# Row maxima, tile additions and gate products of a two-layer attention kernel put into other places of their batch

## What was changed

The maxima of a batch are dealt out anew over the places of the two batches before it. In the first layer 8 (before: 11) are made in the batch just ahead and 13 (before: 10) in the one before that; in the second layer 13 and 8 (before: 14 and 7). `first` and the new `second` are lists for the first two batches. GpSimd's tiles of half 1 are now 1 to 5 (before: 2, 4, 6, 8, 10), VectorE's are 6 to 11. The gate products move from places 5, 8, 11, 14 to 8, 11, 14, 16, the first output rows from 17 to 18.

```diff
-ADDED_BY_POOL = (2, 4, 6, 8, 10)
+ADDED_BY_POOL = (1, 2, 3, 4, 5)
-OUT_AT = ((8, 10, 14), (17, 20, 22))
-GATE_AT, GATE_BANKS = (5, 8, 11, 14), ((1, 5), (7, 5), (1, 5), (7, 5))
+OUT_AT = ((8, 10, 14), (18, 20, 22))
+GATE_AT, GATE_BANKS = (8, 11, 14, 16), ((1, 5), (7, 5), (1, 5), (7, 5))
...
+        self.second = self.scheduled(second, self.beside_banks, 2)
...
-        if isinstance(s, int) and s == 0:
-            return self.first
+        if s < 2:
+            return (self.first, self.second)[s]
         return self.beside[sum(exists(s, ahead) for ahead in (1, 2))]
...
-BESIDE0 = spread("K", 2, (4, 6, 8)) + spread("V", 1, (11, 13, 15)) + [(17, "R", 0, 1), (18, "S", 0, 1)] \
-    + spread("M", 2, evenly(14, 23, 10))
+BESIDE0 = spread("K", 2, (4, 6, 8)) + spread("V", 1, (11, 13, 15)) + [(17, "R", 0, 1), (18, "S", 0, 1)]
 L0 = Layer(0, 96, 32, (7,), [],
-           BESIDE0 + spread("M", 1, placed(1, 0, 1, 1, 1, 1, 1, 1, 1, 1, 1, 1), 10),
-           BESIDE0 + spread("M", 1, placed(2, 2, 2, 2, 2, 1, 1, 2, 1, 2, 1, 2, 1)))
-BESIDE1 = spread("C", 2, (8, 9, 11)) + spread("T", 2, (14, 16, 18)) + [(20, "R", 0, 1), (21, "S", 0, 1)] + spread("M", 2, evenly(17, 23, 7))
+           BESIDE0 + spread("M", 1, placed(1, 0, 1, 1, 0, 1, 1, 1, 1, 1), 13) + spread("M", 2, evenly(11, 23, 13)),
+           BESIDE0 + spread("M", 1, placed(2, 2, 2, 1, 2, 1, 2, 1, 2, 1, 2, 1, 2)) + spread("M", 2, evenly(14, 23, 6)),
+           BESIDE0 + spread("M", 1, placed(2, 0, 1, 1, 1, 1, 2, 1, 2, 1, 2, 1), 6) + spread("M", 2, evenly(12, 23, 13)))
+BESIDE1 = spread("C", 2, (8, 9, 11)) + spread("T", 2, (14, 16, 18)) + [(20, "R", 0, 1), (21, "S", 0, 1)] + spread("M", 2, evenly(16, 23, 8))
+AHEAD1 = placed(1, 1, 1, 1, 1, 1, 0, 1, 1, 0, 1, 1, 0, 1, 1, 1)
 L1 = Layer(1, 64, 64, (7, 1),
            spread("C", 0, (0, 0, 1)) + spread("T", 0, (2, 2, 2)),
-           BESIDE1 + spread("M", 1, evenly(0, 13, 14), 7),
-           BESIDE1 + spread("M", 1, placed(2, 2, 1, 1, 1, 1, 2, 1, 2, 1, 2, 1, 2, 2)))
+           BESIDE1 + spread("M", 1, AHEAD1, 8), BESIDE1 + spread("M", 1, placed(2, 2, 1, 1, 1, 1, 2, 1, 2, 1, 2, 1, 2, 2)),
+           BESIDE1 + spread("M", 1, AHEAD1, 8))
```

More of the change, by code:

```diff
@@ L60, with __init__ @@
 class Layer:
-    def __init__(self, n, spare, group, banks, before, beside, first):
+    def __init__(self, n, spare, group, banks, before, beside, first, second):
         self.n, self.spare, self.group = n, spare, group
```

## The computation

```python
x = x + tanh(g_xattn[0]) * L0_xattn(layernorm(x), ctx, ctx, ...)   # 16 heads of 8, 8 x 56 queries, 1500 keys
x = x + tanh(g_ffn[0])   * L0_ffn(layernorm(x), ...)               # 8 experts, the last winner of the top 2
x = x + tanh(g_xattn[1]) * L1_xattn(layernorm(x), ctx, ...)        # 16 heads of 64, one shared key and value head
x = x + tanh(g_ffn[1])   * L1_ffn(layernorm(x), ...)               # quantised, with a depthwise convolution

# L1_xattn:
q = (xn @ Wq).reshape(b, n, 16, 64) * scale
k, v = split(cn @ Wkv)
attn = softmax(einsum('bhid,bjd->bhij', q, k))
out = einsum('bhij,bjd->bhid', attn, v) @ Wo + (silu(gate) * h) @ Wff2     # h, gate = split(xn @ Wff1)
```

## Where the time went without the edit

| what | before |
|---|---|
| time, median of 3 | 647.8 us |
| the profiled execution's own time | 646.68 us |
| its span in the trace | 644.9 us |
| TensorE (PE) busy | 551.6 us, 86% |
| VectorE (DVE) busy | 442.5 us, 69% |
| ScalarE (ACT) busy | 312.6 us, 48% |
| GpSimd (POOL) busy | 203.6 us, 32% |
| reduction of a maximum (line 713), DVE | 336 times, mean 667 ns |

### Its profile

One profiled execution on the slowest core, in us unless ns is written; L12 is line 12 of the kernel. 1 busy time (PEld: TensorE's weight loads), 2 busy tenths in 40 slices (PEclk: granted clock), 3 DMA queues, 4 the chain that ended last, 5 costly groups with the idle time before them and its releaser, 6 DMA issues.

```text
span 644.9 us, 11793 instructions
## 1 busy us (share of the span) xinstructions
PE 551.6 (86%) x4378; PEld 318.8 (49%) x4378; DVE 442.5 (69%) x1000; ACT 312.6 (48%) x638; POOL 203.6 (32%) x232
## 2 busy tenths in 40 slices
PE   3769999999988849998797999999999998879453
PEld 1426566666657735777543434444444433336332
DVE  4877867876773674656485878777788877643465
ACT  2435777667668424431354455554646364432032
POOL 1300000000000422433103466665747476645100
PEclk9889999999999958999697999999999999989765
DMA  4431423564566242143100101020100000000000
GB/s 135 108 94 23 125 77 102 135 150 136 137 178 174 87 117 50 47 97 69 56 4 1 49 12 49 13 61 1 61 2 12 1 13 1 1 1 1 0 0 15
DMA packets 40480, 38.62 MB, mean 60 GB/s; under 512 B 16768, under 2 KB 32488, under 8 KB 40424
## 3 DMA queue, kind: packets, MB, share of 16 engines
q1 hardware_dynamic: 40424, 37.87, 22.2%
HBM read 26.42 MB, written 0.23 MB: 41 GB/s over the span
## 4 chain that ended last, share of the span: by engine, by line
PE 64%; DVE 22%; issue 6%; ACT 4%; POOL 2%; DVEq 0%; ACTq 0%; POOLq 0%
PE bank L1406 10%; PE bank L1339 9%; DVE mxc L713 7%; PE bank L1394 6%; PE bank L1328 5%; PE bank L1376 5%; PE bank L1543 4%; PE bank L1561 4%; PE bank L1371 4%; PE bank L1378 4%; DVE rsum L756 3%; ACT P L1161 2%; PE bank L1321 2%; PE bank L1603 2%; DVE rsum L743 2%
## 5 line engine op out<-in xcount | busy, mean ns | idle before, releaser
L713 DVE TENSOR_REDUCE mxc<-bank 128x1 f32<-128x500 f32 x336 | 212.1, 667 | 85.4 <-PE bank L1339 82.9
L1161 ACT ACTIVATE P<-bank 125x448 f32<-125x448 f32 x240 | 122.4, 546 | 53.8 <-PE bank L1378 31.8
L391 POOL TENSOR_TENSOR partial<-w,partial 125x448 f32<-125x448 f32 x64 | 73.0, 1155 | 30.2 <-DVE partial L391 22.3
L391 POOL TENSOR_TENSOR partial<-P,partial 125x448 f32<-125x448 f32 x56 | 66.2, 1188 | 51.6 <-DVE partial L391 25.6
L1376 PE MATMUL bank<-QS,KS 128*128 128x448 bf16 x192 | 69.4, 362 | 2.2 <-ACT QB L1142 0.9
L609 POOL TENSOR_TENSOR MB<-mx,mmask 128x224 bf16<-128x224 f32 x16 | 9.0, 561 | 195.4 <-DVE mx L719 195.4
L1371 PE MATMUL bank<-QS,KS 128*128 128x224 bf16 x384 | 66.1, 263 | 3.3 <-ACT P L1161 1.4
L1378 PE MATMUL bank<-QB,KS 128*128 128x448 bf16 x192 | 68.8, 358 | 0.0
L1161 ACT ACTIVATE w<-bank 125x448 f32<-125x448 f32 x96 | 50.4, 551 | 37.9 <-PE bank L1378 36.3
L1339 PE MATMUL bank<-KS,QS 128*128 128x500 bf16 x168 | 62.7, 383 | 6.1 <-DVE mxc L713 5.6
L1371 PEld LDWEIGHTS bank<-QS,KS 128*128 128x128 bf16 x384 | 32.6, 99 | 26.2 <-ACT P L1161 8.2
(11 more groups left out here) (212 smaller groups left out, 916.9 us busy)
## 6 DMA issues: line engine op xcount, KB each, us to landing
xT<-in_ctxT SPq DMA_DIRECT2D x16, 750.0 KB, 4.3
KS<-halves SPq DMA_DIRECT2D x48, 93.8 KB, 2.2
KS<-partial SPq DMA_DIRECT2D x32, 93.8 KB, 2.2
ctxN<-in_ctx SPq DMA_DIRECT2D x4, 750.0 KB
QS<-in_ctx SPq DMA_DIRECT2D x4, 750.0 KB
w<-in_L_ffn_w SPq DMA_DIRECT2D x2, 1024.0 KB
KS<-O SPq DMA_DIRECT2D x16, 93.8 KB, 2.2
KS<-KS SPq DMA_DIRECT2D x8, 187.5 KB, 2.6
```

The costliest lines, as they stand in the source:

```text
L391: unit.tensor_tensor(SP[:, half, :], a, other, ALU.add).then_inc(A[f"sum{half}"], 1)
L713: nc.vector.tensor_reduce(mxc[:, rt * NCH + j:rt * NCH + j + 1], bank[(c + par) % 2][:, 0:CH], AX.X, ALU.max)\
L1161: nc.scalar.activation(probabilities(L, k), score_bank[k % RING_S][0:KT, 0:HALF], ACT.Exp, scale=scale)\
```

## Measured

New time over old: 0.9849, so faster.

The changed kernel took 637.4 us (median of 6 runs, 636.85 to 640.27), the kernel before 646.86 us beside it: a ratio of 0.9849, 95% interval 0.9833 to 0.9864. That is 9.5 us less. The forecast was 641.5 us, 6.3 us less than the 647.8 us known then; the measured 637.4 us lies inside its range of 636 to 647.5 us. The profiled execution has a span of 635.9 us (before: 644.9).

The account below looks back on a forecast made before the run. TensorE was taken to set the pace in both attention stages. Net 2.6 us from the batches, 3 us from the last batch and 0.7 us from the handover sum to 6.3 us, so 641.5 us, between 636 and 647.5.

Parts of the forecast that it names:

- The gain per batch: Steady attention batches of both layers: better spread maxima and unbroken VectorE additions win about 0.3 us each, 3.6 us over 12.
- The bound: Steady batches: a better spread can win at most the time TensorE is not busy, 1.25 us (first layer) or 0.92 us (second).
- The crowded second batch of the first layer: First layer's second batch: 28 maxima instead of 21 bring VectorE to 21.9 us, nearly the whole batch; 1.5 us lost.
- The 0.5 us expected back in the first batch: First layer's first batch: it gives four maxima away and gets about 0.5 us back.
- The last batch: Last batch, first gate product moved to place 8: three more score pairs precede its wait, VectorE loses an addition; 3 us won.
- the way to the other side: Last batch: GpSimd's unbroken additions make six rounding steps 0.8 us longer each, scaling 4.8 us later; with slowed second batch, 650 us.
- The single handover: End of the seventh batch: GpSimd finishes a batch's sums sooner, winning about 0.7 us.

## Looking back

### Why the prediction came out right, and where its terms were wrong

The direction and the range were right. That the total fell into the range was partly luck: the prediction expected nearly half of its 6.3 us from the last batch, which gave nothing, and gains in the steady batches about three times as large as forecast made up for it.

**The main cause.** The kernel became 9.5 us faster (646.86 to 637.4 us) because TensorE waits less in nearly every attention batch. A steady batch went from 22.77 to 21.92 us in the first layer (four such batches) and from 30.56 to 29.51 us in the second (five). In the second layer the cause was separated by putting back one half at a time: with the old additions alone a batch took 30.05 us, with the old maxima alone 30.03 us. So 0.53 us came from the additions and 0.51 us from the maxima, each on a wait of its own. VectorE's addition of 0.61 us at place 5 had stood ahead of the last reciprocal, whose bank TensorE needs for the next product of context and weights; and a maximum's product at place 8 had waited for the reduction of the one at place 6. In the first layer only the maxima were moved, so its change of 2.1 us is theirs. Its gain in a steady batch lies between places 7 and 8, just behind two maxima's products that had waited 0.87 and 0.96 us; no experiment put back the first layer's places one by one.

**The gain per batch (forecast 0.3 us each).** The step was mis-sized: it measured 0.85 and 1.05 us. The bound itself failed in the second layer: the prediction had taken a batch's length less TensorE's busy time, 0.92 us, for the most that could be won, and 1.05 us was won. Busy time fell too, from 29.64 to 29.00 us for the same products, because the records count part of a wait as busy: the wait for the last reciprocal is 0.17 us by TensorE's products and 0.61 us by its weight loads. In the first layer the bound of 1.25 us held, and two thirds of it were won. The waits of the products for maxima (19.3 us in all before, 14.5 us after) do not hold the whole gain either: the share of the additions is a wait of the weight load for the reciprocal, 0.29 us in the changed kernel and 0.82 us with the old additions alone put back.

**The crowded second batch of the first layer (forecast: 1.5 us lost).** Mis-sized: 28 instead of 21 maxima cost 3.4 us (22.78 to 26.20 us). Against a steady batch of the changed kernel, 21.92 us, seven more maxima cost 0.61 us each. The forecast added up VectorE's work (17.22 us and seven times 0.667 us make 21.9) and found that it just fitted. It left out that TensorE, which sets the pace, has seven more products to make: its busy time rose from 21.55 to 23.46 us. The rest is idle time: TensorE's waits for maxima in that batch rose from 1.1 to 2.5 us, although VectorE was busy for only 20.95 of 26.19 us, since at places with two maxima a product finds its bank still unread. The 0.5 us expected back in the first batch came (0.59 us).

**The last batch (forecast: 3 us won by later gate products).** Not won: it got 1.09 us longer, and the wait before the first gate product grew from 5.1 to 6.4 us. The step that failed was to count on the three pairs of scores ahead of the wait, with VectorE's chain taken as unchanged. What the prediction had named as the way to the other side happened: beside GpSimd, which no longer pauses for VectorE, five of the six steps in which VectorE rounds the quantised layer's weights took 1.23 to 1.25 us, where before one did and the others took 0.43 to 0.49 us, and the reciprocals and the scaling queue behind them. With the old additions alone put back one step was slow again and the wait was 3.8 us. The later gates themselves add to it: with the gates alone put back four steps were slow, the first gate product came 0.8 us sooner, and the last batch took 39.92 us against 39.62 us. With the rounding moved behind the gates the wait was gone and the kernel took 630.49 us. So having the rounding ahead of the gates at all costs the changed kernel some 7 us. The slowing by GpSimd alone costs less: with the old additions the last batch was only 0.24 us shorter, because the sums came later and TensorE ran slowly for longer behind the wait (0.58 us for each of the next two score products, 0.53 and 0.35 us in the changed kernel). In single executions a difference of that size in the last batch proves little: with the second layer's old maxima alone put back it took 40.85 us, at a granted clock of 0.87 instead of 0.91.

**The single handover (forecast 0.7 us at the end of the seventh batch).** The mechanism was right and the size near: TensorE's product of the seventh batch's sums, early in the eighth, starts 2.64 us behind that batch's first exponential instead of 3.11 us, and its wait of 0.30 us is gone; with the old additions alone put back it waits 1.24 us. The seventh batch of the second layer itself was 1.85 us shorter, but not for that reason: with the old additions it was as short (24.85 us), with the old maxima it took 26.17 us.

**What the forecast left out.** The stretch behind the last exponential shrank by 1.6 us (51.57 to 49.99 us), and the stage between the layers grew by 0.8 us. No list of the change works in either. In the profiled executions of the five experiments the first of them took 50.8 to 51.4 us, so most of its 1.6 us belongs to the one execution that was profiled. The growth between the layers stood in all five, at 0.7 to 1.0 us; its cause is open.

### What to carry to other kernels

When a batch has a few tenths of idle TensorE time per wait, go through the queue of the engine that is waited for, in its order, and ask of each operation whether something TensorE needs stands behind it: an addition of 0.61 us that nobody was waiting for cost 0.53 us per batch because of where it stood. In the second layer two work lists that free different waits added up; try each alone before believing in either. Do not take the length of a batch less TensorE's busy time for the most that can be won: here 0.92 us was left by that count and 1.05 us was won. When work is moved into a batch, count it on the engine that sets the pace as well. And before making a helper engine work without a break, look for what the other engine does at that time: the same list that won 0.53 us per batch made the rounding 3 us longer (3.7 to 6.8 us) at a place where TensorE waited for it.

### What the hardware showed

GpSimd's additions and VectorE's one-input steps on 128x512 values in SBUF did not run side by side: 0.43 to 0.49 us alone, 1.23 to 1.25 us in step with GpSimd's additions of some 1.23 us each (4.93 us for four at 554.96). Reciprocals and maxima, which read PSUM, kept their 0.84 and 0.67 us beside them.

The Trainium skill says in "SBUF — State Buffer", section "SBUF: two separate sides", that VectorE and GpSimd share a pair of ports under an exclusive lock: a VectorE operation in a two-port mode, or with two inputs in SBUF, and a GpSimd operation take it in turn, each for its whole instruction, and the other blocks fully. By that rule, if the rounding steps ran in such a mode, each rounding step would wait for one GpSimd addition to end, and the trace agrees: steps of 1.24 us, about one addition each.
